# A gated delta-rule block: the delta matmuls moved to the end of a slot, the second layer norm moved forward, and the staging copies paired

**Trace summary.** How to read it: one execution, slowest core, us unless ns; L and a number is a source line. 1 busy time by engine, 2 the same in 40 slices (tenths; PEclk the granted TensorE clock), 3 DMA queues, 4 the chain that set the end, 5 groups by cost and what they waited for, 6 DMA issues and landing times.

```text
span 2705.2 us, 224996 instructions
## 1 busy us (share of the span) xinstructions
PE 2298.0 (85%) x102472; PEld 1742.0 (64%) x102472; DVE 1605.1 (59%) x3940; ACT 1629.6 (60%) x3048; POOL 459.2 (17%) x555
## 2 busy tenths in 40 slices
PE   4778878988888898888889888888988888888875
PEld 2466656666666666666667666666666666666664
DVE  2455356655666665566666556666655666665543
ACT  2555445666666666666666666666665666666544
POOL 1011111111111111111111111111211111121110
PEclk8789789999999999999999999999999999999887
DMA  3334443455555445555544555554445555444541
GB/s 76 84 102 109 112 124 102 123 141 141 146 131 139 117 123 136 142 144 140 138 118 123 133 138 142 144 136 121 122 134 137 140 144 134 130 120 121 134 121 49
DMA packets 692946, 339.10 MB, mean 125 GB/s; under 512 B 551794, under 2 KB 651728, under 8 KB 692816
## 3 DMA queue, kind: packets, MB, share of 16 engines
q1 hardware_dynamic: 692816, 337.67, 47.1%
HBM read 35.57 MB, written 16.78 MB: 19 GB/s over the span
## 4 chain that ended last, share of the span: by engine, by line
PE 77%; issue 10%; DVE 7%; DMA 4%; ACT 1%; SPq 0%; DVEq 0%; ACTq 0%
PE bank L562 14%; PE bank L716 10%; PE bank L695 9%; PE bank L687 9%; PE bank L707 6%; PE bank L585 4%; PE bank L699 4%; PE bank L667 4%; PE bank L614 4%; DMA uq_a<-uqv 4%; PE bank L569 2%; PE bank L629 2%; DVE uqv L1253 2%; PE bank L594 2%; PE bank L579 2%
## 5 line engine op out<-in xcount | busy, mean ns | idle before, releaser
L469 POOL TENSOR_TENSOR state<-moved,edge 128x512 f32<-128x512 f32 x252 | 292.6, 1161 | 1891.5 <-DVE moved L1069 1891.5
L834 ACT ACTIVATE parts<-bank,cf 128x256 f32<-128x256 f32 x512 | 215.1, 471 | 363.6 <-DVE o_col L1063 358.0
L695 PE MATMUL bank<-parts,w_now 32*32 32x64 f32 x16512 | 414.5, 221 | 5.7 <-DMA w_now<-w_row 2.9
L562 PE MATMUL bank<-x_col,w_kqv 128*128 128x512 f32 x768 | 376.3, 634 | 37.1 <-issue 36.4
L699 PE MATMUL bank<-aq_now,delta 32*32 32x16 f32 x16512 | 398.4, 178 | 5.2 <-issue 5.2
L699 PEld LDWEIGHTS bank<-aq_now,delta 32*32 32x32 f32 x16512 | 386.5, 109 | 2.1 <-issue 2.1
L695 PEld LDWEIGHTS bank<-parts,w_now 32*32 32x32 f32 x16512 | 373.4, 110 | 18.1 <-issue 5.9
L716 PE MATMUL bank<-uq_now,s_now 32*32 32x24 f32 x32768 | 360.3, 188 | 18.7 <-issue 18.6
L716 PEld LDWEIGHTS bank<-uq_now,s_now 32*32 32x32 f32 x32768 | 334.1, 106 | 29.5 <-issue 23.0
L1063 DVE TENSOR_TENSOR o_col<-qs,bank 128x64 f32<-128x64 f32 x512 | 89.7, 217 | 431.6 <-PE bank L699 427.8
L1092 DVE COPY_PREDICATED aq<-ci,bank 128x128 f32<-128x128 int32 x256 | 77.1, 301 | 434.2 <-PE bank L687 358.7
(11 more groups left out here) (99 smaller groups left out, 3801.6 us busy)
## 6 DMA issues: line engine op xcount, KB each, us to landing
s_now<-state SPq DMA_DIRECT2D x256, 256.0 KB, 2.7
uq_now<-uqv SPq DMA_DIRECT2D x256, 192.0 KB, 2.6
t_now<-t_t SPq DMA_DIRECT2D x256, 128.0 KB
w_now<-w_row SPq DMA_DIRECT2D x256, 128.0 KB
uq_a<-uqv SPq DMA_DIRECT2D x64, 384.0 KB
low<-uqv SPq DMA_DIRECT2D x64, 384.0 KB
x_col<-in_xt_dram SPq DMA_DIRECT2D x32, 512.0 KB, 3.7
w_a<-w_col SPq DMA_DIRECT2D x64, 256.0 KB
```

The costliest lines, as they stand in the source:

```text
L469: pool.tensor_tensor(state[:, qc, :, :, :].rearrange("p m b v -> p (m b) v"), moved[m % 2][:, :, :, :].rearrange("p m b v -> p (m b) v"), ...
L562: mm = pe.matmul(ps[:, :], w_kqv[:, a, w, f * P:(f + 1) * P], x_col[:, a, :], start=a == 0, stop=a == KT - 1)
L695: pe.matmul(ds_bank[quarter(h), m, :, :].rearrange("p b v -> p (b v)"), w_now[quarter(h), m, :], parts[quarter(h), m, :, :].rearrange("p b ...
L834: act.activation(parts[:, :, b, :], p2_bank, ACT.Copy, scale=cf[:, C_TAKE + b:C_TAKE + b + 1])
```

**Timings so far.**

| | us |
|---|---|
| median of 3 runs | 2707.01 (2696.56 to 2713.71) |
| the profiled execution | 2707.01, its span 2705.2 |
| PE busy (matmuls) | 2298.0 (85%) |
| DVE, ACT, POOL busy | 1605.1 (59%), 1629.6 (60%), 459.2 (17%) |
| mean granted PE clock | 0.94 |
| chain that ended last: PE, issue, DVE, DMA, ACT | 77%, 10%, 7%, 4%, 1% |
| DMA: moved, mean rate | 339.10 MB, 125 GB/s |

**Task.**

```
q, k, v = silu(x @ Wq), silu(x @ Wk), silu(x @ Wv);  log_f = log_sigmoid(x @ Wf1 @ Wf2)
beta = 2 * sigmoid(x @ Wbeta);  k = l2norm(k);  k_ = -beta * k
# per token two steps: (g, a, b, k, v) = (log_f, k_ * exp(log_f), k, 0, 0) and (0, k_, k, k, v)
S = exp(g)[..., None] * S + a[..., None] * (b . S)[:, :, None, :] + k[..., None] * v[:, :, None, :]
o = q . S                                  # after the second step of each token
y = o * sigmoid(x @ Wog1 @ Wog2);  y = y / rms(y) per head * norm_w
x = layernorm(x + y @ Wo)
x = layernorm(x + x @ W.T + b + x @ (up_aux @ lora_up @ lora_down @ down_aux).T)
```

**Patch.** Three things are changed. (1) On PE `deltas` goes behind `right_sides` in each slot; it waits for `o_added` of this slot's updates (register `turn_after`, one ahead of `turn`), `updates` takes the wait for `delta_ready`, ACT's `delta_part` waits for `p2_filled` alone, and SP's load of `t_now` goes behind the loads for updates and right sides. (2) `stage_uq` and `stage_w` become one `stage_pair(c, k)` (U/Q copy, then W copy); the first is issued when U, W and Q are all there. (3) The second layer norm of group j - 2 is done in iteration j: `moments` in slot 6 of DVE in front of the W products, `offsets` in slot 7 in front of the U products, `spread` and `normalise` at the end of ACT's slot 7; the pieces in slot 0 and behind the last iteration go.

```diff
@@ SP
-            def stage_uq(c, k):
+            def stage_pair(c, k):
                 sp.dma_start(uq_a[k % 2][:, :, :],
                              of_chunks(uqv[c][:, :, 0:HF * UQ], PAIR * k, PAIR)).then_inc(a_staged[k % 2].handle, 16)
-            def stage_w(k):
                 sp.dma_start(by_pairs(w_a[k % 2][:, :, :]),
                              of_chunks(by_pairs(w_col[:, :, :]), PAIR * k, PAIR)).then_inc(a_staged[k % 2].handle, 16)
...
                     if n == 0 and there(j + 1):
-                        sp.wait_ge(w_ready.handle, w_ready.at(j + 1, 1))
-                        stage_w(0)
+                        u_made, w_made = held(sp, first, u_ready.at(j + 1, 1)), held(sp, second, w_ready.at(j + 1, 1))
+                        q_made = held(sp, third, q_ready.at(j + 1, 1))
+                        sp.wait_ge(u_ready.handle, u_made)
+                        sp.wait_ge(w_ready.handle, w_made)
+                        sp.wait_ge(q_ready.handle, q_made)
+                        stage_pair(1 - c, 0)
                         if there(j):
                             sp.wait_ge(inv_spread.handle, inv_spread.at(j, GB))
-                        stage_w(1)
-                        u_made, q_made = held(sp, first, u_ready.at(j + 1, 1)), held(sp, second, q_ready.at(j + 1, 1))
-                        sp.wait_ge(u_ready.handle, u_made)
-                        sp.wait_ge(q_ready.handle, q_made)
-                        stage_uq(1 - c, 0)
-                        stage_uq(1 - c, 1)
-
-                    if there(j):
-                        ...
-                        sp.dma_start(t_now[:, :, :], chunk(t_t, n)).then_inc(t_in.handle, 16)
+                        stage_pair(1 - c, 1)
 ... # aq_now, w_now; uq_now, s_now
+                    if there(j):
+                        ...
+                        sp.dma_start(t_now[:, :, :], chunk(t_t, n)).then_inc(t_in.handle, 16)
@@ PE, slot
                 pe.wait_ge(set_up.handle, N_SET_UP)
-                pe.wait_ge(x_turned.handle, turn)
-                pe.wait_ge(t_in.handle, turn16)
                 pe.wait_ge(delta_ready.handle, turn)
-                pe.wait_ge(o_added.handle, turn)
-                deltas()
-
-                pe.wait_ge(set_up.handle, N_SET_UP)
                 pe.wait_ge(w_in.handle, turn16)
...
                 right_sides()
+
+                pe.wait_ge(set_up.handle, N_SET_UP)
+                pe.wait_ge(x_turned.handle, turn)
+                pe.wait_ge(t_in.handle, turn16)
+                pe.wait_ge(o_added.handle, turn_after)
+                deltas()
                 pe.reg_add(turn, turn, 1)
+                pe.reg_add(turn_after, turn_after, 1)
@@ ACT
             def delta_part(j, n):
-                act.wait_ge(p3_filled.handle, p3_filled.at(j, n + 1))
-                act.wait_ge(o_added.handle, o_added.at(j, n - 1))
+                act.wait_ge(p2_filled.handle, p2_filled.at(j, n + 1))
@@ ACT, slot 0
-                if there(j - 3):
-                    spread(j - 3, 1)
                 if next_one:
                     low_part(j + 1, 0)
-                if there(j - 3):
-                    normalise(j - 3, 1, h_row)
@@ ACT, slot 7
                 query(7)
+                if out_of:
+                    spread(j - 2, 1)
+                    normalise(j - 2, 1, h_row)
@@ DVE, slot 0
-                if there(j - 3):
-                    dve.wait_ge(drained["ff"].handle, drained["ff"].at(j - 3, TT // 2))
-                    moments(j - 3, 1, h_row)
-                    offsets(j - 3, 1)
@@ DVE, slot 6, between kb_col (L1226) and w_col (L1233)
+                if out_of:
+                    dve.wait_ge(drained["ff"].handle, drained["ff"].at(j - 2, TT // 2))
+                    moments(j - 2, 1, h_row)
@@ DVE, slot 7, between the turn and the U products (L1253)
                 turn_part(7)
+                if out_of:
+                    offsets(j - 2, 1)
```

More of the change, by code:

```diff
@@ L404, in iteration @@
                         stage_first(0, 0)
+                    if there(j):
+                        left, turned = held(sp, first, p2_filled.at(j, n + 1)), held(sp, second, drained["tt"].at(j, 4))
+                        if n == 0:
+                            sp.wait_ge(drained["tt"].handle, turned)
+                        sp.wait_ge(p2_filled.handle, left)
+                        sp.dma_start(t_now[:, :, :], chunk(t_t, n)).then_inc(t_in.handle, 16)
                     if there(j + 1) and n == 0:
                         sp.wait_ge(a_filled.handle, a_filled.at(j + 1, 1))
-                        stage_uq(1 - c, 2)
-                        stage_w(2)
+                        stage_pair(1 - c, 2)
                     if n == 2 and there(j - 1):
@@ L423, in iteration @@
                         sp.wait_ge(a_filled.handle, a_filled.at(j + 1, 2))
-                        stage_uq(1 - c, 3)
-                        stage_w(3)
+                        stage_pair(1 - c, 3)
                     if n == 0 and there(j - 3):
@@ L520, in _ @@
             turn16 = pe.alloc_register("turn16")
+            turn_after = pe.alloc_register("turn_after")
             part = pe.alloc_register("part")
@@ L796, in _ @@
             pe.reg_mov(turn, 1)
+            pe.reg_mov(turn_after, 2)
             pe.reg_mov(turn16, 16)
@@ L806, in _ @@
             for n in range(2):
[L807 to L812, removed]
                 pe.wait_ge(delta_ready.handle, CH * G + n + 1)
@@ L817, in _ @@
                 updates()
+                if n == 0:
+                    pe.wait_ge(o_added.handle, CH * G + 2)
+                    pe.wait_ge(x_turned.handle, CH * G + 1)
+                    pe.wait_ge(t_in.handle, 16 * (CH * G + 1))
+                    deltas()
                 dense[n](G)
@@ L1027, in _ @@
                 iteration(j, j % 2)
-            spread(G - 1, 1)
-            normalise(G - 1, 1, h_row)
         @block.vector
@@ L1268, in _ @@
                 iteration(j, j % 2)
-            dve.wait_ge(drained["ff"].handle, drained["ff"].at(G - 1, TT // 2))
-            moments(G - 1, 1, h_row)
-            offsets(G - 1, 1)
 _ARGS = ["x", "xt", "Wq", "Wk", "Wv", "Wf1", "Wf2", "Wbeta", "Wog1", "Wog2", "norm_w", "Wo", "ffn_wt", "ffn_b",
```

**Forecast.** Bound: a loop of PE, DVE, then the staging copy. 3.4 us a group, +85 over 25 groups, +2.4 and +2.8 at other groups, -6 at the end: +84, 2791 us; range 2745 to 2848, the forecast's own 2770 to 2815.

**After the run.** New time over old: 1.0416, so slower.

The changed kernel takes 2821.95 us (median of 4, 2795.96 to 2833.31) against 2706.3 before: a ratio of 1.0416, 95% interval 1.0335 to 1.0499. The profiled execution took 2812.75 us, its span is 2810.9 (+105.7).

A forecast was written before the change was run, and what follows sets the result against it.

The forecast's parts named there:

- rival 2: Larger loss: low clock through the V projection (+50) or a copy's whole time paid twice (+45), 2836 to 2849 us; 14%.
- What bounds the kernel: One loop a group: PE to slot 5's right sides, some 21 us of DVE, then the copy; period 78.50 us.
- (a): DVE, slot 6: moments moved into the loop last 1.85 us, idle time absorbs a part; +1.31 us a group.
- (b): DVE, slot 7: wait for ACT's query, Ln and Exp, then shift, in front of the U products; +0.94 us a group.
- (c): PE, deltas behind right sides: DVE's slot 5 subtraction is hidden, -0.33 us a group; new waits and issue work 0.
- rival 4: Not slower: issue gaps behind deltas close in slots 1 to 5, 3.4 us a group back, 2700 us; 7%.
- rival 3: DVE late for o_added in slots 4 and 5, PE stands at deltas up to 1 us each, +50, 2840; 5%.
- (d): Staging: first scores also wait for 256 KB of W behind the U/Q copy; +1.2 us a group.
- rival 1: Smaller loss: the W copy is hidden beside the U/Q copy, or ACT's answer arrives early; about 2757 us; 13%.
- (e): PE, first scores and V projection: longer idle stretch prolongs the low clock, between 0 and 2.3; +0.3 us a group.
- (f): End of the kernel: the second norm comes earlier, removing two normalising waits for a store and late moments; -6 us.
- What would show it: Signs: period 81.9 us; first scores wait 6 us, ended by the W copy; wrong if that wait stays near 3.

The follow-up runs named there:

- e7: The kernel before with the Q products computed twice, making DVE's part of the loop longer, nothing else changed; 2782.9 us, ratio 1.0300.
- e5: The changed kernel with the second norm's spread, shift and normalising back in slot 0, only moments left in slot 6; 2799.8 us, ratio 1.0371.
- e3: The kernel before with only the delta matmuls moved behind the right sides; 2705.5 us, ratio 1.0012 (0.9994 to 1.0031).
- e1: The kernel before with only the staging changed: U/Q and W copies in pairs, behind U, W and Q; 2781.1 us, ratio 1.0278.
- e2: The kernel before with only the second layer norm moved to slots 6 and 7, one group earlier; 2784.3 us, ratio 1.0305.
- e10: The kernel before with four useless matmul calls (3.69 us) in PE's wait ahead of a group's first scores; 2730.7 us, ratio 1.0104.
- e9: e7 with eight narrow matmuls at the end of slot 3 replaced by 128-row ones on other data (output wrong); 2767.8 us, ratio 1.0241.
- e6: e1 with slot 3 reordered, the transposes of the norm's rows ahead of the Q projection; 2778.8 us, ratio 1.0285.

**Why the prediction was right, and where its sizes missed.**

The forecast was 2791 us, slower, in a range of 2745 to 2848; measured 2822. That is inside this range, but outside the forecast's own of 2770 to 2815, between it and rival 2. By its steps:

- **What bounds the kernel**: right. PE, then DVE, then the copy are one loop; the three parts of the table add up to the period in each kernel, and e7's 1.3 us of DVE work are paid in full.
- **(a) moments, +1.31**: 1.13 in e5 over before, with the earlier end of slot 5's turn outside that part. **(b) round trip, +0.94**: 0.81. Both were a little too large, by 0.31 us together.
- **(c) deltas**: -0.31 for the expected -0.33, taken back by 0.3 elsewhere, as e3 shows. That is within the bound of 0.4 us for added issue work, which I had set to 0, but whether it is issue work no run shows. PE waits at `deltas` in slots 6, 7 and 0 only, 0.27, 0.53 and 0.56 us against my 0.5, 0.8 and 1 to 2. The gaps behind `deltas` stayed (0.94 us ahead of slot 7's transposes, 0.93 before), so rival 4 is out. There is no wait at `deltas` in slots 1 to 5, so rival 3 is out.
- **(d) staging, +1.2**: 1.2 in e1, and the wait is ended by the W copy. The copy's data alone counts, not a second fixed part: rival 1 and that half of rival 2 are out. The Trainium skill (DMA: Bandwidth & Descriptors, Queues, rings and completion order) has each DMA engine take the descriptors of a ring in order; e1 agrees: the second copy added 1.20 us, for 1.17 by its bytes.
- **(e) the clock, +0.3**: this is the term that was mis-sized. By (c) and (e) the PE part should have changed by -0.03 us a group; it grew by 1.39 on average (to 53.8 us in its shortest group, 57.8 in its longest). These 1.42 us, less the 0.31 by which (a) and (b) came out smaller, are 1.1 us a group, and over 25 groups 28 of the 31 us by which the forecast was low. So the errors partly cancel. I had only asked what a longer idle stretch does to the scores behind it. The runs show two prices: the low stretch reaches further into the V projection, and another falls in slot 4, where the narrow matmuls of slot 3 end. The second was not in any row of a steady group before, and no run shows why it falls in some groups and not in others. The first is rival 2's mechanism; its bound of 2.3 us held (4.52 us for the V projection on average, 3.99 before).
- **(f) the end, -6**: less, -3.0 from the last group's first scores to the end. The first of the two normalisings no longer waits for the store. The second still does, as ACT's timeline of the changed kernel shows:

```profile
2768.92 2.08 ACT L861 ACTIVATE h_row<-x_row,shift,mean_var 128x256 f32<-128x256 f32 x4
...
2788.88 2.07 ACT L861 ACTIVATE h_row<-h_row,shift,mean_var 128x256 f32<-128x256 f32 x4 [3.72 <-DVE shift L1099]
...
2794.00 2.07 ACT L861 ACTIVATE h_row<-x_row,shift,mean_var 128x256 f32<-128x256 f32 x4 [1.32 <-DMA out_dram<-h_row]
```

  `shift` stands behind the residual add in DVE's order, which itself waits for the last output projection, so the rows are normalised and stored late. From the last group's first scores to the end it is 180.1 us instead of 183.1.
- **What would show it**: a period of 81.9 is what the better groups have; the average is 82.9. The W copy ends the wait of the first scores, as forecast, but the wait is 3.6 us and not 6. This is near the 3 us that I had named as a sign of being wrong, and the sign was a bad one: PE now also waits at `deltas`, 1.36 us a group in slots 6, 7 and 0 by the means above, and its slot 7 takes longer where the clock is low (2.95 us for the transposes above, 1.96 before). I had estimated waits at `deltas` in (c) and not taken them off the 6. Where `deltas` stays in its place the wait does grow by the delay: 4.08 us in e1, 4.69 in e2, 2.87 before. The DVE and copy parts of the loop, not this wait, show the delay.

Sum by the table: 1.94 + 1.23 + 1.39 = 4.56 us a group; with the 82.91 - 78.50 = 4.41 of the chain rows, times 25, 110 us, less some 4 at start and end, is the 105.7 of the span.

**What to carry to other kernels.**

Find the loop that sets the period and keep out of it everything that has no hurry: here 1.9 us of a norm's statistics, with a round trip between two engines, and 256 KB of a copy that could have gone out 4 us earlier were moved from outside it to inside. Then price a delay in front of PE by more than its length: here, where PE's wait of 2.9 us was already followed by the low clock, 1.3 us more of waiting cost 3.4. And measure parts of a change together as well as alone, since their clock terms don't add.

**What the runs showed of the hardware.**

- **A delay of 1.2 to 1.3 us a group cost 3.4 us.** In e1 and e7 the wait in front of the first scores grows from 2.9 to 4.1 us and the granted clock is 0.50 not only there but also 43 us later, in slot 4. The Trainium skill (TensorE: Matmul & The Clock Gate, HAM oscillation) describes a DMA wait between bursts that puts PE back to the half clock every time. The trace agrees for the first scores (0.52 before, 1.00 in e10 with the wait filled).
- **Matmuls with few rows can be followed by a low clock although PE is busy without a gap**: in e7, behind 4 records of matmuls of 8 rows and 4 of 32, the granted clock is 0.50 for 3.4 us in every steady group; with 128 rows in their place (e9) it is 1.00. In the kernel before the same matmuls are followed by the full clock.
- **The period often settles on few values**: 81.9 within 0.3 us in each steady group of e1, e6 and e7, whose delays differ (1.20 and 1.32 us); near 81.9 or 85.3 in 19 of 21 steady groups of the changed kernel, which is the likely reason why its runs spread over 37 us, more than twice as much as the 17 of the kernel before. That last step is argued from one profiled execution. Not every kernel does so: the groups of e9 take anything from 80.1 to 82.0 us.
